# A windowed-attention transformer on eight cores: softmax moved into eight exponentials per unit, norms kept by token, loads and orders rearranged

## The chip, the cores and the metric

One Trainium2 chip, all 8 cores, one program. Each core works on its own part of the batch and no core waits for another. Time is device microseconds of the slowest core. The engines named below are TensorE (PE, its weight loads are PEld), VectorE (DVE), ScalarE (ACT), GpSimd (POOL) and SyncE (SP), which issues all DMA.

## The reference, cut to what matters

The input is four sequences of 512 tokens of width 128. A six-layer stack of windowed attention and feed-forward runs twice (before and after one small full attention), always on a layer-normed input.

```python
x = x + 0.5 * stack(_layernorm(x))      # 6 layers, below
x = x + attention(_layernorm(x))        # one full attention, width 128
x = x + 0.5 * stack(_layernorm(x))

# one layer of the stack: 16 heads of 64, windows of 32 tokens
q, k, v = split(shift_tokens(x) @ Wqkv)
q = l2norm(q) * qs ; k = l2norm(k) * ksc     # per token and head
q, k = rotary(q), rotary(k)
sim = q @ k2.T * 8                            # k2: own window and the one before
attn = softmax(where(mask, -max, sim))
x = x + (attn @ v2) @ Wo
xn = layernorm(shift_tokens(x)) * g + b
x = x + (a * gelu(gate)) @ W2 + b2            # a, gate = split(xn @ W1 + b1)
```

A core holds one batch's 512 tokens as 128 features by 512 columns.

## The kernel before, in words

**Steps and units.** `plan` cuts the work into 24 steps: two runs of the stack, six layers each, two chunks of tokens per layer. In the first run a chunk has 256 tokens. In the second run the first chunk has 256 or 224 tokens and the second has 128. Each step has four units, one for every group of four heads (`GROUPS`), so there are 96 units: 72 with two tiles of 128 tokens (`TL` is 2), 24 with one. A step needs the result `Z` of the step two before it, the same chunk a layer earlier.

**A unit** passes through every engine. PE projects keys and queries (L499 to L502, full-rate split of fp32 into a high and a low part). ACT squares them out of PSUM (L856). DVE multiplies them with the rotary tables (L1115), POOL adds the two products (L1344, L1351). For the norms, PE sums the squares into rows of 32 (`lengths`, L449), DVE clamps (L1160), ACT takes Ln and Exp as a first guess (L880, L883), DVE refines by one Newton step (L1014 to L1019), and PE spreads the keys' inverse norms back over the features (`spread_keys`, L439). DVE scales the keys (L1140) and SP lays them into `khat` with four DMAs (L384). PE then forms the scores in PSUM (L562 adds the mask, L573 the products). Softmax is: DVE row maxima (L1097) and subtraction into `probs` (L1105), POOL times the queries' inverse norm (L1329, which needs the norms turned by DVE, L1177), one Exp of ACT on the whole tile (L874), DVE sums (L1071) and reciprocals (L1074), POOL times the reciprocal (L1336). DVE transposes in blocks of 32 (L1083). The blocks are copied into a banded matrix `band`: own-window blocks by ACT for three of the four row quarters (`place_own`, L834) and by DVE for the first (L1151, `PLACED_TOO` is 1), previous-window blocks by ACT (`place_past`, L845 to L850). PE multiplies `band` with the values (L598), ACT saves (L811), PE projects to the output (L611).

**Once a step** come the centring, the variance (L449), its root, the spread of the root (L439), the two halves of the feed-forward (L653), Gelu by ACT between two table loads (L917, L922, L924), the way down (L680), and `Z` (L1220). ACT and DVE then form the next step's input `xs` (L785, L794, L1035).

**What sets the order.** Every engine runs in the order in which its `body` lists the work, with `unit(work, u - k)` and `step(work, n - k)` for units and steps some places back; waits are counts on semaphores. Nothing is scheduled at run time, so an engine that waits holds all behind it. At the start SP loads everything in one row, and ACT and POOL split all six weight parts into high and low before the first unit.

## Time and profile before

| | us |
|---|---|
| median of 3 runs | 1051.88 (1048.24 to 1053.08) |
| the profiled execution | 1049.13 |
| its span on the slowest core, core 3 | 1047.3 |
| spans of the eight cores | 1038.1 to 1047.3 |
| PE busy in that span | 891.7 (85%) |
| DVE busy | 759.2 (72%) |
| ACT busy | 734.9 (70%) |
| POOL busy | 483.3 (46%) |

A busy time is the union of an engine's instructions. PE's matmuls are pipelined, so the time of one is longer than what it adds in a row of like ones: such a row is read by its start and its whole length in the timeline. For the other engines the mean of one is close to what one costs, less an overlap where the instruction reads PSUM. The profiled execution spends 1.8 us outside the span.

### The profile page before, as it was taken

The numbers are of one execution on the slowest core, as the hardware profiler recorded it, in microseconds if no ns is written. First come the engines' busy times: TensorE is split into PE (matmuls) and PEld (weight loads), VectorE is DVE, ScalarE is ACT, GpSimd is POOL, SyncE is SP. The second block draws the span as 40 slices with busy tenths as digits, with TensorE's granted clock in tenths as the row PEclk, the third lists the DMA queues.
The fourth block names the chain that finished last, engine by engine and source line by source line (L and its number), as shares of the span: only waits on it lengthen the run. The fifth ranks groups of instructions, "written<-read, shape, count | busy, mean of one in ns | idle before, by whom it ended". The sixth has DMA issues, their size and how long they took to land.

```text
span 1047.3 us, 35793 instructions; the slowest of 8 cores (1038.1 to 1047.3 us)
## 1 busy us (share of the span) xinstructions
PE 891.7 (85%) x13808; PEld 721.9 (69%) x13808; DVE 759.2 (72%) x1861; ACT 734.9 (70%) x1744; POOL 483.3 (46%) x463
## 2 busy tenths in 40 slices
PE   2789989999999999999767689898888998999985
PEld 1677767777777777777644467777777776777774
DVE  2688878888888888888524486786886876867861
ACT  2468768878788787777633257787778876777763
POOL 4355536446546556545400154555544544554420
PEclk9889999999999999999868689999999999989995
DMA  8131132123113113213400013231131131131100
GB/s 248 24 100 43 49 94 56 46 69 82 39 44 99 53 42 97 60 32 100 144 0 1 8 36 85 56 97 43 41 101 51 39 91 52 40 103 42 40 14 10
DMA packets 71639, 64.68 MB, mean 62 GB/s; under 512 B 33584, under 2 KB 59952, under 8 KB 71216
## 3 DMA queue, kind: packets, MB, share of 16 engines
q1 hardware_dynamic: 71472, 62.40, 21.4%
q8 instruction: 112, 1.84, 0.8%
q14 instruction: 55, 0.45, 0.2%
HBM read 37.67 MB, written 0.18 MB: 36 GB/s over the span
## 4 chain that ended last, share of the span: by engine, by line
PE 32%; ACT 20%; DVE 16%; issue 15%; DMA 8%; SPq 5%; POOL 3%; DVEq 0%; ACTq 0%; POOLq 0%
DMA khat<-k_normed 7%; ACT band L850 5%; PE psum L653 5%; PE psum L439 5%; SPq L384 4%; ACT band L834 4%; PE psum L573 3%; PE psum L449 3%; DVE q_terms L1115 3%; PE psum L598 3%; PE psum L680 3%; DVE row_sum L1071 2%; ACT squares L856 2%; PE psum L499 1%; ACT probs L874 1%
## 5 line engine op out<-in xcount | busy, mean ns | idle before, releaser
L1329 POOL TENSOR_TENSOR probs<-probs,inv_q 128x512 f32<-128x512 f32 (+1 forms) x96 | 91.0, 948 | 209.7 <-DVE probs L1105 209.7
L1336 POOL TENSOR_TENSOR probs<-probs,inv_sum 128x512 f32<-128x512 f32 (+1 forms) x96 | 89.8, 936 | 182.9 <-DVE inv_sum L1074 182.9
L1351 POOL TENSOR_TENSOR q_rotated<-q_terms 128x512 f32<-128x512 f32 (+2 forms) x96 | 106.8, 1113 | 110.0 <-DVE q_terms L1115 109.3
L834 ACT ACTIVATE band<-probs_t 32x256 f32<-32x256 f32 (+1 forms) x288 | 109.3, 380 | 45.3 <-DVE probs_t L1083 41.2
L499 PE MATMUL psum<-xs,wqk_split 128*128 128x256 f32 (+2 forms) x384 | 123.8, 322 | 18.1 <-POOL wv_split L1315 11.9
L1115 DVE SCALAR_TENSOR_TENSOR k_terms<-psum,vecs,rotary 128x512 f32<-128x512 f32 (+2 forms) x192 | 118.6, 659 | 19.4 <-ACT squares L856 19.3
L573 PE MATMUL psum<-khat,q_rotated 64*32 64x128 f32 x5216 | 102.5, 281 | 35.3 <-DMA khat<-k_normed 31.6
L439 PEld LDWEIGHTS psum<-inv_rows,row_sel 128*128 128x128 f32 x768 | 97.4, 195 | 33.5 <-DVE inv_rows L1019 29.8
L502 PE MATMUL psum<-xs,wqk_split 128*128 128x256 f32 (+2 forms) x384 | 113.3, 295 | 6.3 <-DVE xs L1035 6.3
L1115 DVE SCALAR_TENSOR_TENSOR q_terms<-psum,vecs,rotary 128x512 f32<-128x512 f32 (+2 forms) x192 | 118.0, 656 | 0.7 <-ACT squares L856 0.4
L856 ACT ACTIVATE squares<-psum 128x512 f32<-128x512 f32 (+2 forms) x192 | 96.4, 523 | 31.1 <-PE psum L502 29.9
L439 PE MATMUL psum<-inv_rows,row_sel 128*128 128x64 f32 (+1 forms) x768 | 103.2, 278 | 16.3 <-DVE inv_rows L1019 16.3
L573 PEld LDWEIGHTS psum<-khat,q_rotated 64*32 64x32 f32 x5216 | 76.2, 108 | 55.1 <-issue 39.6
L1344 POOL TENSOR_TENSOR k_rotated<-k_terms 128x512 f32<-128x512 f32 (+2 forms) x96 | 106.4, 1108 | 16.5 <-DVE k_terms L1115 15.7
L850 ACT ACTIVATE band<-probs_t 32x256 f32<-32x256 f32 (+1 forms) x288 | 109.5, 380 | 3.4
L598 PE MATMUL psum<-band,V 128*64 128x128 f32 (+2 forms) x1344 | 109.2, 297 | 2.8 <-ACT band L850 0.4
L500 PE MATMUL psum<-xs,wqk_split 128*128 128x256 f32 (+2 forms) x384 | 111.2, 290 | 0.0
L611 PE MATMUL psum<-heads_out,wo 128*128 128x256 f32 (+2 forms) x384 | 97.9, 382 | 3.3 <-ACT heads_out L811 3.3
L880 ACT ACTIVATE log_norm<-norm 128x128 f32<-128x128 f32 (+1 forms) x96 | 28.4, 296 | 97.0 <-DVE norm L1160 95.5
L499 PEld LDWEIGHTS psum<-xs,wqk_split 128*128 128x128 f32 x384 | 77.5, 202 | 26.6 <-issue 24.3
L598 PEld LDWEIGHTS psum<-band,V 128*64 128x64 f32 x1344 | 80.8, 141 | 15.5 <-ACT band L850 7.9
L1071 DVE TENSOR_REDUCE row_sum<-probs 128x8 f32<-128x512 f32 (+1 forms) x96 | 59.2, 616 | 35.5 <-ACT probs L874 34.9
(134 smaller groups left out, 1978.5 us busy)
## 6 DMA issues: line engine op xcount, KB each, us to landing
khat<-k_normed SPq DMA_DIRECT2D x208, 64.0 KB, 2.0
wqk<-w_qk_dram SPq DMA_DIRECT2D x48, 256.0 KB, 3.5
wv<-w_v_dram SPq DMA_DIRECT2D x12, 512.0 KB, 5.2
wo<-w_o_dram SPq DMA_DIRECT2D x12, 512.0 KB, 5.0
khat<-k_normed SPq DMA_DIRECT2D x80, 56.0 KB, 2.0
rotary<-rot_dram SPq DMA_DIRECT2D x2, 2048.0 KB, 10.8
w<-w_dram SPq DMA_DIRECT2D x12, 341.0 KB, 3.7
khat<-khat SPq DMA_DIRECT2D x48, 64.0 KB, 2.6
```

The source lines that it names most:

```text
L439: last = mm(by_window[:, 0:tiles_of(q), q, :], row_sel[:, q, :], rows[:, 0:tiles_of(q) * WIN], start=True, stop=True)
L499: mm(out, high, xs[:, 0, 0:TOK[n]], start=True, stop=False)
L500: mm(out, low, xs[:, 0, 0:TOK[n]], start=False, stop=False)
L502: last = mm(out, high, xs[:, 1, 0:TOK[n]], start=False, stop=True)
L573: last = mm(bank.rearrange("p (i j s) -> p i j s", i=2, s=2 * WIN)[:, :, j, :], q_rotated[rows, w % 2, ab, WIN * i:WIN * (i + 1)], khat[ro ...
L598: last = mm(p_heads[rows_out[hh], pair, P * j:P * j + wide], V[:, m % 3, j, feats[hh]], band[:, j, 2 * pair + hh, 0:wide], start=(j == 0 a ...
L834: last = run(band[rows, 0:nj, :, WIN * q:WIN * (q + 1)].rearrange("p j h t -> p h j t"), by_head(w)[rows, :, 0:nj, 1, :], ACT.Copy)
L850: last = run(band[WIN * (q - 1):WIN * q, 0:nj, :, WIN * q:WIN * (q + 1)].rearrange("p j h t -> p h j t"), by_head(w)[rows, :, 0:nj, 0, :], ...
L856: run(squares[:, qk, :, 0:TOK[w // GROUPS]], bank[:, :, 0:TOK[w // GROUPS]], ACT.Square).then_inc(squared, 1)
L1115: last = v.scalar_tensor_tensor(out=dst[:, half::2, 0:TOK[n]], in0=src[:, half, 0:TOK[n]].unsqueeze(1).to_broadcast([P, 2, TOK[n]]), scala ...
L1344: tt(k_rotated[:, :, 0:t], k_terms[:, 0::2, 0:t], k_terms[:, 1::2, 0:t], ALU.add).then_inc(k_rot, 1)
L1351: tt(q_rotated[:, w % 2, :, 0:t], q_terms[:, 0::2, 0:t], q_terms[:, 1::2, 0:t], ALU.add).then_inc(q_rot, 1)
```

## The change

**Softmax.** Subtraction, the scaling by POOL, DVE's sums and the turning of the norms are gone. DVE takes negated maxima and multiplies them by the queries' inverse norms (`scale_max`, 128x8). ACT then reads the scores from PSUM and writes exp(score x norm - max x norm), with the norm as its scale operand, the product as its bias operand, and the row sum as a second output. Scale and bias are one number per partition, so one instruction covers one head of one tile, 64 columns: eight in a unit of two tiles, four in a unit of one, 672 in all. `probs` has two buffers. The next scores in PSUM now wait for the exponentials.

**Norms by token.** POOL adds the two halves of the squares (two instructions, 128x256 each); PE sums them with the squares as weights and four columns of `head_sel` as the moving side; norms are then 128x16 where they were 128x128. The spread back is eight matmuls with 32 columns of weights. The once-a-step variance and its spread follow the same pattern, and so do the three big layer norms, which also run in two halves.

**Places.** All four own-window blocks are copied by DVE; ACT keeps the previous-window blocks.

**Start.** The loads are put in another order, the rotary table is loaded in halves, the two last weight parts are split later, and the order lists of all five engines are written anew.

```diff
-PLACED_TOO = 1
+PLACED_TOO = WPT
 KEY_SET = GH * 16
+NORMS = 2 * CTL * GH
...
-            for dst, src in ((X[:], x_t), (row_sel[:].rearrange("p q m -> p (q m)"), spread_sel)):
-                sp.dma_start(dst, src).then_inc(state_in, 16)
-            for dst, src in ((vecs[:], vec), (head_sel[:], sel), (identity[:], ident), (mask_in, mask),
-                             (role[:], roles), (attn_w[:].rearrange("p a m -> p (a m)"), a_w)):
+            for c in range(2):
+                sp.dma_start(X[:, chunk(c)], x_t[:, chunk(c)]).then_inc(state_in[c], 16)
+            sp.dma_start(identity[:], ident).then_inc(consts_in, 16)
+            load_layer(0, 0)
+            for dst, src in ((vecs[:], vec), (head_sel[:], sel)):
                 sp.dma_start(dst, src).then_inc(consts_in, 16)
-            sp.dma_start(rotary[:], rot).then_inc(consts_in, 16)
-            for part in (0, 1, V_LOAD, 2, 3, O_LOAD, UP_LOAD, DOWN_LOAD):
+            sp.dma_start(rotary[:, :, chunk(0)], rot[:, :, chunk(0)]).then_inc(rot_first[0], 16)
+            load_layer(0, 1)
+            sp.dma_start(mask_in, mask).then_inc(mask_loaded, 16)
+            for part in (V_LOAD, 2, 3):
                 load_layer(0, part)
+            sp.dma_start(rotary[:, :, chunk(1)], rot[:, :, chunk(1)]).then_inc(rot_first[1], 16)
+            for part in (O_LOAD, UP_LOAD, DOWN_LOAD):
+                load_layer(0, part)
+            for dst, src in ((role[:], roles), (attn_w[:].rearrange("p a m -> p (a m)"), a_w)):
+                sp.dma_start(dst, src).then_inc(late_in, 16)
...
+            def sum_by_token(sums, part, t):
+
+                for j in range(-(-t // P)):
+                    m = min(P, t - P * j)
+                    last = mm(sums[0:m, j:j + 1], part[:, P * j:P * j + m], mean_w[:, 0:1], start=True, stop=True)
...
             def lengths(w):
 
-                pe.wait_ge(squared, 2 * w + 2)
-
-                need(pe, clamped, w)
+                n = w // GROUPS
                 need(pe, k_norm, w)
-                tl = TL[w // GROUPS]
-                for qk in range(2):
-                    last = sum_to_rows(pL[:, qk * CTL * WIN:(qk * CTL + tl) * WIN], head_sel[:],
-                                       [squares[:, qk, half, :] for half in range(2)], tl)
+                for a in range(2):
+                    pe.wait_ge(sq_added, 2 * w + 1 + a)
+                    for j in range(TL[n]):
+                        m = rows_in(n, j)
+                        last = mm(pL[0:m, 1 - a, j, :], square_sums[:, 1 - a, P * j:P * j + m], head_sel[:, 0:GH],
+                                  start=True, stop=True)
                 last.then_inc(summed, 1)
 
             def spread_keys(w):
 
+                n = w // GROUPS
+                if w == 0:
+                    pe.wait_ge(identity_scaled, 1)
                 pe.wait_ge(rooted, w + 1)
-                need(pe, k_norm, w)
-                spread(inv_rows[:, 1, :], p_ksp, lambda q: with_window(w // GROUPS, q)).then_inc(spread_k, 1)
+                for j in range(TL[n]):
+                    m = rows_in(n, j)
+                    for h in range(GH):
+                        last = mm(p_ksp[HALF * h:HALF * (h + 1), P * j:P * j + m],
+                                  inv_norm[0:m, w % 2, 1, j, h:h + 1].to_broadcast([m, HALF]), scaled_identity[0:m, 0:m],
+                                  start=True, stop=True, skip_group_check=True)
+                last.then_inc(spread_k, 1)
...
-            def place_own(w):
-
-                m = w // GROUPS
-                act.wait_ge(transposed, w + 1)
-                need(act, valued, w)
-                for q in range(PLACED_TOO, min(WPT, WINS[m])):
-                    rows, nj = slice(WIN * q, WIN * (q + 1)), with_window(m, q)
-                    last = run(band[rows, 0:nj, :, WIN * q:WIN * (q + 1)].rearrange("p j h t -> p h j t"),
-                               by_head(w)[rows, :, 0:nj, 1, :], ACT.Copy)
-                last.then_inc(placed, 1)
...
             def exponentials(w):
 
-                act.wait_ge(scaled, w + 1)
-                used = TL[w // GROUPS] * GH
-                run(probs[:, 0:used, :], probs[:, 0:used, :], ACT.Exp, scale=QK_SCALE * ROOT_UP).then_inc(expd, 1)
+                tl = TL[w // GROUPS]
+                act.wait_ge(biased, w + 1)
+                need(act, transposed, w - 1)
+                need(act, sums_inverted, w - 1)
+                for h in range(GH):
+                    for j in range(tl):
+                        r = tl * h + j
+                        last = run(probs[:, w % 2, r, :], score_rows(w)[:, r // (2 * tl), r % (2 * tl), :], ACT.Exp,
+                                   bias=exp_bias[:, w % 2, r:r + 1], scale=inv_norm[:, w % 2, 0, j, h:h + 1],
+                                   accum_out=row_sum[:, w % 2, r:r + 1])
+                last.then_inc(expd, 1)
...
-            def sum_rows(w):
+            def invert_sums(w):
 
                 used = TL[w // GROUPS] * GH
                 dve.wait_ge(expd, w + 1)
-                v.reduce_sum(row_sum[:, 0:used], probs[:, 0:used, :], AX_X).then_inc(rows_summed, 1)
-                dve.wait_ge(rows_summed, w + 1)
-                need(dve, normed, w)
-                v.reciprocal(inv_sum[:, 0:used], row_sum[:, 0:used]).then_inc(sums_inverted, 1)
+                need(dve, normed, w - 1)
+                v.reciprocal(inv_sum[:, w % 2, 0:used], row_sum[:, w % 2, 0:used]).then_inc(sums_inverted, 1)
...
+            def maxima(w):
 
                 used = TL[w // GROUPS] * GH
-                by_bank = lambda rows: rows[:, 0:used].rearrange("p (b r) -> p b r", b=2)
-                return pS[:, :, 0:used * WIN].rearrange("p b (r s) -> p b r s", s=2 * WIN), used, by_bank
-
-            def maxima(w):
-
-                banks, used, by_bank = scores_of(w)
                 dve.wait_ge(scored, w + 1)
-                need(dve, shifted, w)
-                v.reduce_max(by_bank(row_max), banks, AX_X).then_inc(maxed, 1)
-
-            def subtract_max(w):
-
-                banks, used, by_bank = scores_of(w)
+                need(dve, biased, w - 1)
+                v.tensor_reduce(row_max[:, w % 2, 0:used].rearrange("p (b r) -> p b r", b=2), score_rows(w), AX_X, ALU.max,
+                                negate=True).then_inc(maxed, 1)
+
+            def scale_max(w):
+
+                tl = TL[w // GROUPS]
+                by_head = lambda rows: rows[:, w % 2, 0:tl * GH].rearrange("p (h j) -> p h j", h=GH)
                 dve.wait_ge(maxed, w + 1)
-
-                need(dve, transposed, w)
-                v.tensor_tensor(probs[:, 0:used, :].rearrange("p (b r) s -> p b r s", b=2), banks,
-                                by_bank(row_max).unsqueeze(3).to_broadcast([P, 2, used // 2, 2 * WIN]),
-                                ALU.subtract).then_inc(shifted, 1)
+                dve.wait_ge(rooted, w + 1)
+                need(dve, expd, w - 1)
+                v.tensor_tensor(by_head(exp_bias), by_head(row_max),
+                                inv_norm[:, w % 2, 0, 0:tl, :].rearrange("p j h -> p h j"), ALU.mult).then_inc(biased, 1)
...
-            def scale_scores(w):
-
-                tl = TL[w // GROUPS]
-                pool.wait_ge(shifted, w + 1)
-                pool.wait_ge(q_turned, w + 1)
-                by_head = probs[:, 0:tl * GH, :].rearrange("p (h j) s -> p h j s", h=GH)
-                inv = inv_q[:, w % 2, 0:tl, 0:GH].rearrange("p j h -> p h j")
-                tt(by_head, by_head, inv.unsqueeze(3).to_broadcast([P, GH, tl, 2 * WIN]),
-                   ALU.mult).then_inc(scaled, 1)
+            def add_squares(w, qk):
+
+                t = TOK[w // GROUPS]
+                need(pool, summed, w)
+                tt(square_sums[:, qk, 0:t], squares[:, qk, 0, 0:t], squares[:, qk, 1, 0:t], ALU.add).then_inc(sq_added, 1)
+
+            def add_key_squares(w):
+
+                pool.wait_ge(squared, 2 * w + 1)
+                add_squares(w, 1)
+
+            def add_query_squares(w):
+
+                pool.wait_ge(squared, 2 * w + 2)
+                add_squares(w, 0)
...
             for buf in (khat, band, band_past):
                 nc.gpsimd.memset(buf[:], 0.0).then_inc(cleared, 1)
             pool.wait_ge(cleared, CLEARED)
-            for part in SPLIT_ORDER:
+            for part in SPLIT_IN_SLOT[1]:
                 split_low(0, part)
```

**ACT, in a step of the first run, from the first squares behind the input to the second exponentials after them.** Before:

```order
L856 ACTIVATE squares<-psum 128x512 x2
L821 ACTIVATE V<-psum 128x512
L880 ACTIVATE log_norm<-norm 128x128
L883 ACTIVATE psum<-log_norm 128x128
L834 ACTIVATE band<-probs_t 32x4x2x32 x3
L811 ACTIVATE heads_out<-psum 128x512
L845 ACTIVATE band_past<-probs_t 32x128
L847 ACTIVATE band<-probs_t 32x4x32
L850 ACTIVATE band<-probs_t 32x4x2x32 x3
L856 ACTIVATE squares<-psum 128x512
L804 ACTIVATE wqk_split<-wqk 128x512
```

After:

```order
L884 ACTIVATE squares<-psum 128x512
L848 ACTIVATE heads_out<-psum 128x512
L884 ACTIVATE squares<-psum 128x512
L907 ACTIVATE probs,row_sum<-psum,exp_bias,inv_norm 128x64 x8
L841 ACTIVATE wqk_split<-wqk 128x512
L917 ACTIVATE log_norm<-norm 128x16
L920 ACTIVATE psum<-log_norm 128x16
L884 ACTIVATE squares<-psum 128x512
L848 ACTIVATE heads_out<-psum 128x512
L860 ACTIVATE V<-psum 128x512
```

The single Exp (L874) is a block of eight (L907), placed ahead of the weight split, the copies L834 are gone, and the norms' Ln and Exp have 16 columns.

**PE, around the feed-forward of a step of the first run (L653 and L680 before, L681 and L708 after).** Before:

```order
L449 MATMUL psum<-squares,head_sel 32x64 x16
L562 MATMUL psum<-mask,identity 128x256 x2
L573 MATMUL psum<-khat,q_rotated 32x2x64 x32
L653 MATMUL psum<-ln_aff,w 128x256 x2
L653 MATMUL psum<-ln_aff,w 85x256
L653 MATMUL psum<-ln_aff,w 128x256 x2
L653 MATMUL psum<-ln_aff,w 85x256
L680 MATMUL psum<-hidden,w 128x256 x3
L439 MATMUL psum<-inv_rows,row_sel 128x2x32 x4
L611 MATMUL psum<-heads_out,wo 128x256 x2
```

After:

```order
L563 MATMUL psum<-head_sel,square_sums 128x4 x4
L681 MATMUL psum<-ln_aff,w 128x256 x2
L681 MATMUL psum<-ln_aff,w 85x256
L681 MATMUL psum<-ln_aff,w 128x256 x2
L681 MATMUL psum<-ln_aff,w 85x256
L708 MATMUL psum<-hidden,w 128x256 x3
L590 MATMUL psum<-mask,identity 128x256 x2
L601 MATMUL psum<-khat,q_rotated 32x2x64 x32
L576 MATMUL psum<-scaled_identity,inv_norm 32x128 x8
```

The sixteen small matmuls of the sum are four, with the squares as weights, and the four of the spread are eight. A unit's scores stood ahead of the feed-forward and now stand behind it, between the way down and the next projections; the output projection (L611) that stood there is elsewhere.

**SP, the first loads of the program.** Before:

```order
L356 DMA X<-x_t_dram 128x512
L356 DMA row_sel<-spread_sel_dram 128x512
L359 DMA vecs<-vec_dram 128x78
L359 DMA head_sel<-sel_dram 128x32
L359 DMA identity<-ident_dram 128x128
L359 DMA V<-mask_dram 128x1536
L359 DMA role<-roles_dram 128x2
L359 DMA attn_w<-a_w_dram 128x640
L360 DMA rotary<-rot_dram 128x4096
L345 DMA wqk<-w_qk_dram 128x512 x2
L347 DMA wv<-w_v_dram 128x1024
```

After:

```order
L365 DMA X<-x_t_dram 128x256 x2
L366 DMA identity<-ident_dram 128x128
L354 DMA wqk<-w_qk_dram 128x512
L369 DMA vecs<-vec_dram 128x78
L369 DMA head_sel<-sel_dram 128x32
L370 DMA rotary<-rot_dram 128x8x256
L354 DMA wqk<-w_qk_dram 128x512
L372 DMA V<-mask_dram 128x1536
L356 DMA wv<-w_v_dram 128x1024
L354 DMA wqk<-w_qk_dram 128x512 x2
```

The first weight part (`wqk`) stood behind nine loads, all of the rotary table among them; it now stands behind three, and only half of the table stands ahead of the values' weights (`wv`).

## Rows read from the trace of the kernel before

**Rows 1.** The page, busy time, share of the span and instructions.

```profile
PE 891.7 (85%) x13808; PEld 721.9 (69%) x13808; DVE 759.2 (72%) x1861; ACT 734.9 (70%) x1744; POOL 483.3 (46%) x463
```

**Rows 2.** Stretches: busy us of PE, PEld, DVE, ACT, POOL (instructions); clock, DMA.

```profile
65.00:505.00 440.00, 403.18 (x6758) 327.26 (x6758) 364.94 (x812) 350.98 (x789) 240.85 (x208) 1.00 0.25 67
640.00:1000.00 360.00, 322.02 (x5280) 269.24 (x5278) 276.00 (x776) 278.31 (x716) 177.26 (x193) 0.97 0.21 59
```

**Rows 3.** Timeline of DVE, four of the 24 writes of Z: start, length.

```profile
101.91 0.48 DVE L1220 SCALAR_TENSOR_TENSOR Z<-psum,vecs,Z_mid 128x256 f32<-128x256 f32 x1 [0.35 <-PE psum L680]
...
509.21 0.49 DVE L1220 SCALAR_TENSOR_TENSOR Z<-psum,vecs,Z_mid 128x256 f32<-128x256 f32 x1 [0.34 <-PE psum L680]
...
661.70 0.48 DVE L1220 SCALAR_TENSOR_TENSOR Z<-psum,vecs,Z_mid 128x256 f32<-128x256 f32 x1 [0.61 <-PE psum L680]
...
1017.39 0.45 DVE L1220 SCALAR_TENSOR_TENSOR Z<-psum,vecs,Z_mid 128x224 f32<-128x224 f32 x1 [0.52 <-PE psum L680]
```

**Rows 4.** The page, the chain that ended last, by engine.

```profile
PE 32%; ACT 20%; DVE 16%; issue 15%; DMA 8%; SPq 5%; POOL 3%; DVEq 0%; ACTq 0%; POOLq 0%
```

**Rows 5.** The page, costliest groups: busy, mean ns, idle before and its releaser.

```profile
L573 PE MATMUL psum<-khat,q_rotated 64*32 64x128 f32 x5216 | 102.5, 281 | 35.3 <-DMA khat<-k_normed 31.6
```

**Rows 6.** Groups by form of ACT: count, busy us, mean ns.

```profile
L834 ACT ACTIVATE band<-probs_t 32x256 f32<-32x256 f32 x196 | 81.1, 414 | 34.4 <-DVE probs_t L1083 31.4
...
L874 ACT ACTIVATE probs<-probs 128x512 f32<-128x512 f32 x72 | 45.1, 626 | 16.6 <-POOL probs L1329 15.8
...
L834 ACT ACTIVATE band<-probs_t 32x128 f32<-32x128 f32 x92 | 28.2, 306 | 10.9 <-DVE probs_t L1083 9.8
...
L899 ACT ACTIVATE centred<-psum,vecs 128x256 f32<-128x256 f32 x13 | 6.2, 475 | 5.5 <-PE psum L623 5.2
...
L750 ACT ACTIVATE ln_log<-psum,eps 128x64 f32<-128x64 f32 x18 | 5.7, 316 | 5.8 <-PE psum L449 5.8
...
L893 ACT ACTIVATE ln_sq<-psum 128x256 f32<-128x256 f32 x13 | 4.9, 375 | 0.0
...
L791 ACT ACTIVATE xs<-Z 64x32 fp32r<-64x32 f32 x1 | 0.2, 209 | 0.0
```

**Rows 7.** Timeline of ACT, three Gelus in a row.

```profile
223.09 1.19 ACT L922 ACTIVATE gate<-psum,vecs 128x256 f32<-128x256 f32 x3 [1.31 <-PE psum L653]
```

**Rows 8.** Groups by form of DVE.

```profile
L1071 DVE TENSOR_REDUCE row_sum<-probs 128x8 f32<-128x512 f32 x72 | 49.2, 683 | 25.3 <-ACT probs L874 24.7
L1105 DVE TENSOR_TENSOR probs<-psum,row_max 128x512 f32<-128x512 f32 x72 | 49.1, 682 | 0.8
...
L1151 DVE COPY band<-probs_t 32x256 f32<-32x256 f32 x72 | 24.1, 335 | 0.6
```

**Rows 9.** Groups by form of POOL.

```profile
L1329 POOL TENSOR_TENSOR probs<-probs,inv_q 128x512 f32<-128x512 f32 x72 | 76.3, 1060 | 156.2 <-DVE probs L1105 156.2
...
L1344 POOL TENSOR_TENSOR k_rotated<-k_terms 128x256 f32<-128x256 f32 x24 | 17.5, 727 | 3.1 <-DVE k_terms L1115 3.0
```

**Rows 10.** Timeline of PE in the first run, three rows of matmuls.

```profile
141.54 1.00 PE L439 MATMUL psum<-inv_rows,row_sel 128*128 128x64 f32 x8
...
147.30 0.69 PE L449 MATMUL psum<-squares,head_sel 128*32 128x64 f32 x32
...
157.49 1.31 PE L598 MATMUL psum<-band,V 128*64 128x160 f32 x16
```

**Rows 11.** The start: first 25 us; first weight split; first sum of squares.

```profile
0.00:25.00 25.00, 5.57 (x20) 2.98 (x20) 6.32 (x16) 6.85 (x12) 11.64 (x12) 1.00 0.84 260
...
18.07 1.24 ACT L804 ACTIVATE wqk_split<-wqk 128x512 fp32r<-128x512 f32 x2 [8.93 <-DMA wqk<-w_qk_dram]
...
30.63 1.03 PE L449 MATMUL psum<-squares,head_sel 128*32 128x64 f32 x32
```

**Rows 12.** Chain in order of time: the layer norm before the full attention.

```profile
548.01 1.14 PE psum L455 x2
...
555.97 2.07 PE psum L464 x2
```

529 lines of the change are left out of this document (279 added, 250 removed).

## The prediction, on record before the changed kernel ran

> **What bounds the kernel now.** I read the page's busy shares first [rows 1]: PE 85%, DVE 72%, ACT 70%, POOL 46%. Shares over the whole span mix a start, a middle and an end that starve every engine, so I read the two steady stretches next [rows 2]. From 65 to 505 us, in the first run of the stack, PE is busy 403.2 of 440 us (91.6%), DVE 83%, ACT 351.0 (80%), POOL 55%. From 640 to 1000 us, in the second run, PE has 322.0 of 360 (89.4%) and ACT 278.3 (77%). The writes of Z give the pace [rows 3]: ten steps from 101.91 to 509.21 us are 40.7 us each, and five pairs of a long and a short step from 661.70 to 1017.39 are 71.1 us each. So a step of the first run holds 37.3 us of PE and 32.5 us of ACT, and a pair of the second 63.6 us of PE and 55.0 of ACT. PE is the bound, with 3.4 us of holes in a step. The chain that ended last says the same with more spread: PE 32%, ACT 20%, DVE 16%, 15% issue, DMA 8% [rows 4]. One kind of hole has a name: PE waits 31.6 us in all for the keys' DMA ahead of the scores [rows 5].
>
> The question for this change is therefore what ACT becomes, because it is the engine that takes on work while it is the second or third busiest, and 7.5 us a step is all that separates it from the pace.
>
> **ACT: what goes.** Three copies of own-window blocks per unit at 0.414 us, or 0.306 in the short units, 109.3 us in all (81.1 + 28.2) [rows 6]. One Exp of 0.626 [rows 6] in each of 72 units, and some 0.41 in 24: 55 us. The norms' Ln and Exp shrink from 128 columns to 16. The two sizes of the copies give the price of a column, (414 - 306) / 128 = 0.84 ns, so each loses 0.09 us: 0.19 per long unit, 0.08 per short one, 16 us. Together 180 us.
>
> **ACT: what comes.** 672 exponentials of 64 columns from PSUM, with a scale and a bias operand and a row sum. No row shows one. Its parts can be priced: Ln from PSUM with a bias operand, 64 columns, is 0.316 us; a scale operand adds 0.475 - 0.375 = 0.10 (same source and columns, with and without it) [rows 6]; so 0.416 alone. In a row, three Gelus from PSUM with bias take 1.19 us instead of 3 x 0.475, an overlap of 0.12 each [rows 7], so 0.30 to 0.31 in a block of eight. The row sum is the unknown. Below, it costs nothing (it could not be less: no other work of the same instruction goes away with it). Above, it costs as much as the smallest instruction ACT has, 0.209 us [rows 6], and it also ends the overlap of its neighbours: 0.416 + 0.209 = 0.62. I take 0.10 on top of 0.31, as if the write of the sum only ended the overlap. That is **c = 0.41 us** for one, between 0.31 and 0.62, nearer the low end because the row of Gelus shows that operands do not end the overlap. The Trainium skill (ScalarE: Activation LUTs, What ACT_TABLE_LOAD costs) gives 186 ns + 0.833 per column, 93 for each operand of one number per partition and 93 of overlap, an estimate of 0.33 before the row sum; by it c would be 0.43, ACT's step below 38.1, and the forecast 7 us later.
>
> A step of the first run then needs of ACT 32.5 - 4 x (1.24 + 0.63 + 0.19) + 32c = 24.3 + 32c: **37.4 us at 0.41** (34.2 at 0.31, 44.1 at 0.62). A pair of the second run needs 41.2 + 48c: 60.9 us (56.1, 71.0). The whole is 735 - 180 + 276 = 831 us, 79% of the old span.
>
> **PE: small moves.** The sum of squares was 32 hardware passes in 0.69 us; it becomes 8 passes with full weights and 4 moving columns. Eight passes with full weights take 1.00 us in the spread of key norms [rows 10], so I take +0.3 per unit. That spread becomes 16 passes with 32 columns of weights and 128 moving. They lie between 16/32 of 0.69 = 0.35 and 1.31, sixteen passes with 64 columns of weights [rows 10]; I take 0.65, nearer the first because four column groups can run at once there too: -0.35. The once-a-step variance and root lose about 0.6 us a step by the same rates. So PE goes from 37.3 to 36.5 us a step, and from 63.6 to 62.4 a pair. The changed sum loads full weights for four columns of work, and the eight passes cost what weight loads cost, 0.125 us each by the spread. The Trainium skill (TensorE: Matmul & The Clock Gate, LDWEIGHTS) puts a weight load at its columns / 1.2 ns, an estimate of 0.107 us here; by it PE would be 0.6 us a step and 0.9 a pair lower, and where PE is the bound, in the second run, the five pairs would end 5 us earlier.
>
> **DVE and POOL are not on the path.** DVE loses the subtraction (0.682) and the sums (0.683) and gains three block copies (0.335 each) [rows 8], and its norm steps shrink: from 83% to below 80%. POOL loses a scaling of 1.06 and gains two additions of 0.73 [rows 9]: from 55% to 59%. If their cover went, DVE's 1.0 us of copies would show in the heads' start.
>
> **New waits.** Scores in PSUM were free for the next unit after maxima and subtraction, 1.35 us; now after maxima, a tiny multiply and eight exponentials, some 4.4 us, of a unit's 10.2. PE has projections queued behind the scores. DVE's reciprocal waits for the last exponential, with the next clamp, root and transpose queued behind; the two products ahead of it hide most. Against that, softmax as a chain loses 0.68 + 1.06 + 0.63 + 0.68 and two hops and gains 8c = 3.3: about level. The own blocks' copies now run beside the previous ones', 1.2 us less. The keys' norms gain a POOL addition, 0.7, and lose 0.5 in smaller DVE and ACT steps. Where nothing overlaps, four times (two fills, two drains), I count 1 to 1.5 us each: 5.
>
> **The start.** 18.07 us pass until the first weight part has landed, with DMA at 260 GB/s, and 30.63 until the first sum of squares [rows 11]. Ahead of and with that part stand 4.12 MB (by the columns in the order), 15.8 us at that rate, so 2.2 us are latency. In the changed program ACT's first squares stand behind the splits of `wv`; up to it are 3.27 MB, 12.6 + 2.2 = 14.8 us. Two splits of 0.62 [rows 11], POOL's last low part (1.1 to 1.3, the 1.06 of rows 9 being a like one) and two additions (1.5) give 18.7, with the hops between them 20. That is **-10.5 us**. The layer norm between the runs takes 8.0 us from its mean to the first matmul on its result [rows 12]; with halves that overlap and sums of 2 columns where there were 128, 6.2: -3.5 for two.
>
> **The sum.** PE as the bound filled 91.6% of a step. With ACT as the bound at 37.4 and PE right behind at 36.5, I take 93% of ACT: 40.2 us, 0.5 less than before, -5 over ten steps. In the second run PE stays the bound: 62.4 / 0.895 = 69.7, 1.4 less per pair, -6 with five pairs (one of them shared with a fill). -10.5 - 3.5 - 5 - 5 - 6 = **-30 us**: the span goes to 1017.3, the execution to 1019.1. The profiled execution lies 2.75 us below the median of the runs, so I forecast **1022 us**.
>
> **Rival 1, the holes close too.** Softmax passes through fewer engines, and the new orders could put the keys' DMA ahead in time. If PE's 31.6 us behind that DMA fall to a few, and ACT at c = 0.31 leaves room, another 27 us go: 995 us. For it: the DMA wait is the largest named hole. Against it: ACT at 92% has little slack to be on time.
>
> **Rival 2, ACT is the new bound and the kernel is slower.** The place is the block of eight exponentials. At 95% filled, ACT's step is (24.3 + 32c) / 0.95, and it eats up the -25 us of everything else when a step reaches 43.2 us, at c = 0.52. At c = 0.55, two thirds of the way to the upper bound, a step is 44.1, ten are +34, a pair is 67.6 / 0.95 = 71.2, level: 1052 + 34 - 19 = **1067 us**. For it: 672 instructions that are nearly all fixed cost, on an engine that was not idle. Against: the parts that rows price sum to 0.31.
>
> **Rival 4, copies and POOL get in each other's way.** Four copies a unit on DVE run while POOL is busy 59% of the time. If a copy had to wait for a POOL instruction that is under way, it would wait 0.59 x 0.53 = 0.31 us on average, 1.25 a unit: DVE would stand at 92% like ACT, a step at some 41.5 us and a pair at 72: 1045. The rows speak against it: 0.335 for 256 columns is half of 0.683 for 512 [rows 8], so the copies of before show no such waits. The Trainium skill (SBUF — State Buffer, Who interferes with whom) says that a DVE copy in a two-port mode and GpSimd exclude each other.
>
> **Rival 3, nothing measurable.** ACT at c = 0.51 to 0.53 makes steps slower by what the start gives: 1047 to 1057.
>
> **Chances.** Forecast (1003 to 1047) 0.44, rival 1 0.21, rival 2 0.21, rival 3 0.09, rival 4 0.05. About 0.5% is what a measurement of this kernel can tell from no change. So faster 0.70, same 0.09, slower 0.21. Faster is the forecast, rival 1 and rival 4. The range takes in rival 1 with 5 us for its own spread, and rival 2 up to c = 0.55; c = 0.62 would give 1052 - 19 + 57 + 18 = 1108, and that tail is left out with the part of rival 2 above its middle: 990 to 1065.
>
> **What would show it.** Right: first sum of squares near 20 us; a row of eight L907 near 3.3 us; ACT at 79 to 82% of the span and 92% in the first run; the L834 group gone; a step at 40 us and a pair at 70. Wrong: ACT below 90% with a step under 39 (rival 1), or a block of L907 over 4 us and PE idle behind it (rival 2). Sums of L563 far from 1.0 us a unit would mis-size PE.

## The result and the profile after

The changed kernel takes **1044.97 us** (median of 16 runs, 1034.95 to 1061.82) beside 1050.89 for the kernel before in the same session. Five of its 16 runs fell in a slower state that the kernel before has as well, and the ratio is taken without such runs: 0.9927, with a 95% interval of 0.9898 to 0.9956. That is faster by 0.7%, where 2.75% was forecast. The sign was right and the time lies in the range, but three quarters of the gain are missing. The profiled execution takes 1043.92 us, 5.2 less than that of before.

The page of the changed kernel: busy time, the chain that ended last, and five of the costliest groups (busy time, mean ns of one, idle time before it and its releaser).

```profile
PE 887.1 (85%) x11774; PEld 713.9 (69%) x11774; DVE 701.5 (67%) x1973; ACT 819.4 (79%) x2713; POOL 511.2 (49%) x559
...
issue 31%; POOL 20%; PE 18%; DVE 14%; ACT 14%; DMA 1%; SPq 0%; DVEq 0%; POOLq 0%; ACTq 0%
...
L907 ACT ACTIVATE probs<-psum,exp_bias,inv_norm 128x64 f32<-128x64 f32 x672 | 263.2, 409 | 6.2 <-DVE exp_bias L1156 4.4
L907 ACT ACTIVATION_READ_ACCUMULATOR probs<-psum,exp_bias,inv_norm 128x1 f32 x672 | 140.2, 209 | 0.0
...
L563 PE MATMUL psum<-head_sel,square_sums 128*128 128x4 f32 (+1 forms) x672 | 94.8, 253 | 34.5 <-POOL square_sums L1374 34.2
...
L601 PE MATMUL psum<-khat,q_rotated 64*32 64x128 f32 x5216 | 104.5, 286 | 3.4 <-DMA khat<-k_normed 3.3
L1129 DVE RECIPROCAL inv_sum<-row_sum 128x8 f32<-128x8 f32 (+1 forms) x96 | 18.9, 197 | 112.5 <-ACT probs L907 112.5
```

Beside [rows 1], ACT rose from 70 to 79% as forecast, and PE stayed at 85%. What matters is in the last column. PE's wait for the keys' DMA, 31.6 us in [rows 5], is 3.3 now; a wait of 34.2 for the sums of squares has taken its place. DVE waits 112.5 us for the exponentials. In the chain that ended last PE fell from 32% [rows 4] to 18%, and POOL and issue hold half of it.

The steady first run of the stack on the slowest core (core 1), and below it on core 2, which is more like the other six: length, then busy time of PE, PEld, DVE, ACT and POOL, the granted clock, the DMA share and GB/s.

```profile
95.00:518.60 423.60, 378.45 (x5465) 305.60 (x5463) 311.92 (x790) 369.10 (x1213) 234.58 (x230) 0.97 0.23 63
```

```profile
95.00:508.00 413.00, 369.13 (x5482) 300.28 (x5482) 311.94 (x791) 366.30 (x1210) 234.80 (x230) 0.99 0.25 68
```

The writes of Z on core 1, the same four as in [rows 3]:

```profile
95.57 0.48 DVE L1272 SCALAR_TENSOR_TENSOR Z<-psum,vecs,Z_mid 128x256 f32<-128x256 f32 x1 [0.94 <-PE psum L708]
...
518.61 0.49 DVE L1272 SCALAR_TENSOR_TENSOR Z<-psum,vecs,Z_mid 128x256 f32<-128x256 f32 x1 [0.94 <-PE psum L708]
...
666.33 0.48 DVE L1272 SCALAR_TENSOR_TENSOR Z<-psum,vecs,Z_mid 128x256 f32<-128x256 f32 x1 [0.94 <-PE psum L708]
...
1013.07 0.45 DVE L1272 SCALAR_TENSOR_TENSOR Z<-psum,vecs,Z_mid 128x224 f32<-128x224 f32 x1 [0.85 <-PE psum L708]
```

Core 1 alone would say 42.3 us for a step of the first run (40.7 before). But the other seven cores need 41.0 to 41.4, and in the kernel before all eight need 40.3 to 40.7. So I take the writes of Z of all eight cores. As a mean over the cores, before and after:

| from the start to | before | after | moved | forecast |
|---|---|---|---|---|
| first write of Z | 100.5 | 92.8 | -7.7 | -10.5 |
| eleventh (ten steps of the first run) | +404.2 | +413.9 | **+9.7** | **-5** |
| twelfth | +36.8 | +37.0 | +0.2 | |
| thirteenth (drain, layer norms, full attention, fill) | +113.0 | +108.0 | -5.0 | -3.5, and most of -5 |
| twenty-third (five pairs) | +357.0 | +348.8 | -8.2 | -6 |
| last | +26.6 | +26.6 | 0.0 | |

That is -11.0 for the mean core. Another 6 us are lost because the span of the slowest core is 11.9 us longer than the mean of the eight in the profiled execution after, and 5.9 before. The one line of the table that goes against the forecast is the first run of the stack: 14.7 us away.

The cores differ by their granted clock. Between the first and the eleventh write of Z it is full on core 5 all along, and a step takes 41.0 us there. On the other seven it falls to half, from 2.4 to 1.2 GHz, for 3.4 to 27.3 us in all; core 1 has the 27.3 us and the 42.3 us a step. One such fall on core 1 (windows, then the row of the feed-forward's first matmuls in it and the same row in the next step, at full clock):

```profile
341.00:344.90 3.90, 2.72 (x21) 2.17 (x17) 3.31 (x7) 3.77 (x8) 3.23 (x4) 1.00 0.59 156
344.90:348.30 3.40, 3.40 (x9) 2.19 (x8) 1.50 (x4) 2.89 (x6) 2.87 (x3) 0.50 0.15 55
...
342.54 1.21 PE L563 MATMUL psum<-head_sel,square_sums 128*128 128x4 f32 x8 [1.16 <-POOL square_sums L1374]
343.75 4.36 PE L681 MATMUL psum<-ln_aff,w 128*128 128x256 f32 x12
...
385.24 1.20 PE L563 MATMUL psum<-head_sel,square_sums 128*128 128x4 f32 x8 [1.27 <-POOL square_sums L1374]
386.44 2.83 PE L681 MATMUL psum<-ln_aff,w 128*128 128x256 f32 x12
```

The row takes 4.36 us instead of 2.83. PE had waited about 1.2 us for the sums of squares ahead of both rows, so that wait alone does not decide whether the clock falls; what does is not shown.

Two stretches at PE that answer to [rows 11, 12]: the first sum of squares at the start, and the layer norm between the runs from its mean (L470) to the first matmul on its result (L482).

```profile
22.52 1.87 PE L563 MATMUL psum<-head_sel,square_sums 128*128 128x4 f32 x8 [0.28 <-POOL square_sums L1374]
...
557.49 1.13 PE L470 MATMUL psum<-X,mean_w 128*128 128x256 f32 x4 [1.31 <-DVE X L1332]
...
563.67 2.07 PE L482 MATMUL psum<-Z,attn_w 128*128 128x512 f32 x2 [0.52 <-DVE Z L1068]
```

Finally one turn of the softmax in the changed kernel, from one unit's exponentials to the next unit's: first DVE, then POOL, then ACT (start, length, instruction, idle time before it). I call the exponentials of one unit its **block**.

```profile
290.88 0.41 DVE L1234 TENSOR_TENSOR Z_mid<-Z,psum 128x256 f32<-128x256 f32 x1
292.29 0.20 DVE L1129 RECIPROCAL inv_sum<-row_sum 128x8 f32<-128x8 f32 x1 [1.00 <-ACT probs L907]
...
293.65 0.71 DVE L1138 STREAM_TRANSPOSE probs_t<-probs 128x512 f32<-128x512 f32 x1 [1.10 <-POOL probs L1390]
...
294.74 0.68 DVE L1146 TENSOR_REDUCE row_max<-psum 128x8 f32<-128x512 f32 x1
295.46 0.17 DVE L1156 TENSOR_TENSOR exp_bias<-row_max,inv_norm 128x8 f32<-128x8 f32 x1
295.55 1.17 DVE L1205 COPY band<-probs_t 32x256 f32<-32x256 f32 x4
```

```profile
292.57 1.04 POOL L1390 TENSOR_TENSOR probs<-probs,inv_sum 128x512 f32<-128x512 f32 x1 [1.12 <-DVE inv_sum L1129]
```

```profile
289.03 0.41 ACT L907 ACTIVATE probs<-psum,exp_bias,inv_norm 128x64 f32<-128x64 f32 x1
289.34 0.19 ACT L907 ACTIVATION_READ_ACCUMULATOR probs<-psum,exp_bias,inv_norm 128x1 f32 x1
289.43 0.40 ACT L907 ACTIVATE probs<-psum,exp_bias,inv_norm 128x64 f32<-128x64 f32 x1
...
294.71 1.27 ACT L878 ACTIVATE band<-probs_t 32x256 f32<-32x256 f32 x3
...
296.50 0.39 ACT L907 ACTIVATE probs<-psum,exp_bias,inv_norm 128x64 f32<-128x64 f32 x1
```

No engine is idle for long here, and yet the turn is serial: block (289.03 to 292.26), inverse, normalisation on POOL, transpose; then the past copies on ACT (to 295.98) and two short instructions of the layer norm; then the next block, after 7.47 us. Maxima and bias run beside the copies on DVE, and the bias is ready at 295.63, 0.87 us ahead of the block. That is the rule: over the first run the bias is ready 0.6 to 1.4 us (means of the four places in a step) ahead of the block, and every block starts as soon as ACT has ended the instruction ahead of it. The kernel before took 7.4 us for its shortest turn, with other parts in it: a subtraction (0.68), a scaling on POOL (1.06), one exponential (0.63) and a row sum (0.68) [rows 6, 8, 9], 3.05 us, where now a block of 3.1 us stands. But subtraction and scaling ran beside ACT's copies there (the scaled scores were ready 0.6 to 2.3 us ahead of the exponential, means of the four places), so the two sums are not the same stretch of the chain; the next section cuts it finer.

### The profile page after: what moved, and what is told of

Read it like the earlier page. It is cut to its first block, busy times and chain, and to the rows that moved or that the text cites. A ratio compares the mean times of both kernels' runs of the same rounds, so it can differ in the third digit from the quotient of the medians.

```text
span 1042.1 us, 32817 instructions; the slowest of 8 cores (1021.7 to 1042.1 us)
## 1 busy us (share of the span) xinstructions
PE 887.1 (85%) x11774; PEld 713.9 (69%) x11774; DVE 701.5 (67%) x1973; ACT 819.4 (79%) x2713; POOL 511.2 (49%) x559
## 4 chain that ended last, share of the span: by engine, by line
issue 31%; POOL 20%; PE 18%; DVE 14%; ACT 14%; DMA 1%; SPq 0%; DVEq 0%; POOLq 0%; ACTq 0%
ACT probs L907 7%; PE psum L681 5%; POOL k_rotated L1398 4%; POOL q_rotated L1405 4%; POOL probs L1390 4%; POOL square_sums L1374 4%; DVE band L1205 4%; PE psum L708 3%; POOL wqk_split L1363 3%; PE psum L563 2%; DVE k_terms L1167 2%; ACT squares L884 2%; ACT band L878 2%; PE psum L520 1%; DMA wv<-w_v_dram 1%
## 5 line engine op out<-in xcount | busy, mean ns | idle before, releaser
L1374 POOL TENSOR_TENSOR square_sums<-squares 128x256 f32<-128x256 f32 (+2 forms) x192 | 122.6, 648 | 405.8 <-ACT squares L884 405.1
L907 ACT ACTIVATE probs<-psum,exp_bias,inv_norm 128x64 f32<-128x64 f32 x672 | 263.2, 409 | 6.2 <-DVE exp_bias L1156 4.4
L907 ACT ACTIVATION_READ_ACCUMULATOR probs<-psum,exp_bias,inv_norm 128x1 f32 x672 | 140.2, 209 | 0.0
L517 PE MATMUL psum<-xs,wqk_split 128*128 128x256 f32 (+2 forms) x384 | 126.0, 328 | 5.8 <-ACT xs L829 3.5
L563 PEld LDWEIGHTS psum<-head_sel,square_sums 128*128 128x128 f32 (+1 forms) x672 | 91.6, 197 | 51.8 <-issue 28.6
L520 PE MATMUL psum<-xs,wqk_split 128*128 128x256 f32 (+2 forms) x384 | 114.3, 298 | 12.7 <-DVE xs L1092 12.7
L563 PE MATMUL psum<-head_sel,square_sums 128*128 128x4 f32 (+1 forms) x672 | 94.8, 253 | 34.5 <-POOL square_sums L1374 34.2
L878 ACT ACTIVATE band<-probs_t 32x256 f32<-32x256 f32 (+1 forms) x288 | 110.0, 382 | 3.4
L518 PE MATMUL psum<-xs,wqk_split 128*128 128x256 f32 (+2 forms) x384 | 112.1, 292 | 0.0
L1205 DVE COPY band<-probs_t 32x256 f32<-32x256 f32 (+1 forms) x384 | 107.3, 279 | 6.5
L1129 DVE RECIPROCAL inv_sum<-row_sum 128x8 f32<-128x8 f32 (+1 forms) x96 | 18.9, 197 | 112.5 <-ACT probs L907 112.5
L639 PE MATMUL psum<-heads_out,wo 128*128 128x256 f32 (+2 forms) x384 | 93.1, 376 | 0.0
```

The costliest lines, as they stand in the source:

```text
L517: mm(out, high, xs[:, 0, 0:TOK[n]], start=True, stop=False)
L520: last = mm(out, high, xs[:, 1, 0:TOK[n]], start=False, stop=True)
L563: last = mm(pL[0:m, 1 - a, j, :], square_sums[:, 1 - a, P * j:P * j + m], head_sel[:, 0:GH], start=True, stop=True)
L878: last = run(band[WIN * (q - 1):WIN * q, 0:nj, :, WIN * q:WIN * (q + 1)].rearrange("p j h t -> p h j t"), by_head(w)[rows, :, 0:nj, 0, :], ...
L907: last = run(probs[:, w % 2, r, :], score_rows(w)[:, r // (2 * tl), r % (2 * tl), :], ACT.Exp, bias=exp_bias[:, w % 2, r:r + 1], scale=inv ...
L1205: last = v.tensor_copy(band[rows, 0:nj, :, WIN * q:WIN * (q + 1)].rearrange("p j h t -> p h j t"), by_head[:, :, 0:nj, 1, :])
```

## How a step is cut into five pieces

In every run here, four blocks lie between two writes of Z. The pieces are: from Z to the first block, from block to block three times, and from the last block to Z. Their mean lengths in us (starts read from the timelines of ACT and DVE between 110 and 470 us, on cores 0, 2, 3, 4 and 7, 24 to 40 steps for each kernel) tell more than any busy share. The order lists differ between the kernels, so from before to after only the sum of the pieces is like for like; the experiments differ from the changed kernel by one edit, and there each piece can be compared. The last columns are the time that ACT and PE were not busy in a step, the median of the eight cores, for the runs up to e10.

```
                     Z-b1   b1-b2  b2-b3  b3-b4  b4-Z    step    ACT idle  PE idle
before                3.10  10.95   7.38   9.17   9.97   40.58    7.91      3.25
after                 5.39   7.90   9.63   7.51  10.96   41.39    4.55      4.46
e1_no_sum             5.44   7.16   9.21   6.79   9.83   38.42    4.52      2.17
e2_block_late         5.38   7.88   9.60   9.09  10.57   42.52    5.27      4.89
e3_input_first        5.27   7.89   9.62   7.50  10.67   40.96    4.26      4.28
e5_act_places         5.99   9.17  11.04   8.95  11.86   47.01    4.98      7.70
e6_dve_sums           5.38   7.80   9.60   7.50  10.38   40.65    6.59      3.91
e7_block_mid          5.43   7.89   9.62  10.64   7.54   41.12    4.14      4.66
e8_norm_twice         5.39   8.66  10.75   8.56  10.81   44.16    7.41      5.41
e9_short_split        5.39   7.81   9.62   7.50  10.71   41.04    5.34      4.44
e10_before_short      3.10  10.62   7.43   8.82   9.95   39.92    8.41      2.61
e12_norm_after        5.39   7.88  10.80   7.53  11.18   42.79
e13_chain_first       5.39   7.88   8.74  11.10  12.13   45.23
e15_ff_block          3.21  12.92   9.58   7.51  10.60   43.81
e16_sums_mid          5.39   7.80   9.62  10.64   7.52   40.97
```

Part of these differences is the granted clock. The same steps on all eight cores, between 92 and 500 us, sorted by whether the clock was full throughout (number of steps, piece 5, step):

```
                     full clock             with a fall
before               70    9.92   40.34      2    9.82   43.26
after                49   10.61   41.07     19   12.12   42.55
e1_no_sum            72    9.83   38.43      0
e2_block_late        16    9.27   41.35     55   10.82   42.83
e5_act_places        16   10.56   45.44     48   12.12   47.28
e6_dve_sums          57   10.01   40.25     15   11.56   42.04
e7_block_mid         50    7.48   41.08     21    7.72   41.60
e8_norm_twice        13   10.64   43.71     59   10.95   44.37
e9_short_split       62   10.60   40.92      6   12.18   42.88
e10_before_short     76    9.91   39.66      4    9.83   42.40
e12_norm_after       25   10.57   42.12     47   11.86   43.38
e13_chain_first       3   10.79   43.76     63   12.17   45.35
e15_ff_block          0                     66   10.62   43.89
```

In the changed kernel all 19 falls lie in piece 5, and a step with one is 1.5 us longer. At full clock the step is 0.73 us longer than before; in the mean of all steps it is 0.97. So about a quarter of what the first run lost is the clock.

The three turns between blocks, cut once more at the end of the transpose (steps at full clock):

```
                    block to end of transpose    from there to the next block
before                5.01   4.33   3.69            5.83   3.05   5.39
after                 5.31   5.87   5.31            2.60   3.78   2.19
e1_no_sum             4.58   5.32   4.58            2.58   3.92   2.20
e5_act_places         5.31   5.87   5.31            3.89   5.08   3.43
e6_dve_sums           5.30   5.85   5.30            2.48   3.71   2.21
e8_norm_twice         6.31   6.70   6.31            2.39   3.81   2.18
```

Each edit below changes the part in which its work stands, by about that work, and leaves the other part alone to within 0.2 us. In e6 the sum leaves ACT and comes back on DVE within the same part, and that part stays.

## The experiments

Ratios are to the kernel before, with 95% intervals; microseconds over or under the changed kernel are the difference of its ratio from that of e0, 0.9924, times 1050.9. The changed kernel itself, repeated in the first group:

> The changed kernel itself, to stand beside the others of this group. Ratio to the kernel before 0.993 (0.989 to 0.996). The granted clock of the slowest core should again be lower than that of the fastest, and the slowest core should not always be the same one.

It gave 0.9924 (0.9897 to 0.9951). Its slowest core is core 7, at a mean clock of 0.920, and its fastest core 1, at 0.937.

**Row sums left out (e1).**

```diff
-                                   bias=..., scale=..., accum_out=row_sum[:, w % 2, r:r + 1])
+                                   bias=..., scale=...)
```

> The 672 row sums that ride on the exponentials are left out (the sums are set once to 1, so the probabilities aren't normalised); the instructions on the other engines stay. The trace of the changed kernel has a second instruction for each (reading the accumulator, 209 ns on average), and a block of eight takes 3.1 us. Theory 1, the chain: the time hangs on the one block of eight in each step that stands ahead of the last unit's squares on ScalarE, and the other three blocks lie beside TensorE's work. A block should shrink by 0.6 to 1.3 us, so the time falls by 0.6 to 1.3 us a step, 13 to 27 us over 21 steps (ratio to before 0.965 to 0.98). Rival, ScalarE's load: each of 84 blocks counts, 0.6 to 1.3 us each, 50 to 105 us (ratio 0.90 to 0.945). If neither counts, ratio 0.99.

0.9323 (0.9290 to 0.9356), 63 us less. The block shrank from 3.1 to 2.46 us, so the row sum had cost 0.08 to 0.09 us an exponential:

```profile
PE 863.8 (88%) x11774; PEld 699.7 (72%) x11774; DVE 701.0 (72%) x1974; ACT 756.7 (77%) x2041; POOL 511.5 (52%) x559
...
270.24 2.46 ACT L907 ACTIVATE probs<-psum,exp_bias,inv_norm 128x64 f32<-128x64 f32 x8
```

ACT lost 62.7 us of busy time and the span 64.8. My theory of one bad place (13 to 27 us) fell. It looked as if ACT's load had become the bound, one to one. But pieces 2 and 4 shrank by some 0.7 us each, about what one block had lost, which a serial chain does too. And part of the 63 us is the granted clock: no step of its first run has a fall, and at full clock a step is 2.6 us shorter, which is four times what a block lost. Both readings were open.

**The block of u-3 behind the squares (e2), or behind the affine step (e7).**

In both, DVE's `invert_sums(u - 3)` follows behind `key_products(u - 1)`, and POOL's `normalise_probs` of the same unit behind `rotate_keys(u - 1)`. On ACT, e2:

```diff
-                unit(exponentials, u - 3)
                 unit(square_keys, u - 1)
                 unit(square_queries, u - 1)
+                unit(exponentials, u - 3)
```

and e7:

```diff
-                unit(exponentials, u - 3)
                 unit(square_keys, u - 1)
...
                 step(affine, n - 2)
+                unit(exponentials, u - 3)
                 step(gates, n - 2)
```

> Order alone: on ScalarE the exponentials of unit u-3 stand behind the squares of unit u-1 instead of ahead of them, on VectorE the inverse sums of u-3 behind the products of u-1, on GpSimd the normalisation of u-3 behind both rotations of u-1. Theory 1: TensorE's wait of 1.3 us for the sums of squares in each step's feed-forward part goes, the sums of squares come up to 3 us sooner, and the time falls by 1 to 2 us a step, 20 to 40 us (ratio to before 0.955 to 0.975), less what the values of u-3, now 1.3 us later, cost the heads behind them. Rival, ScalarE's load: the same work in another order, so at most 0.3 us a step (ratio 0.988 to 0.996).

> As the run with the block behind the squares, but behind the affine step as well, so that it stands where ScalarE waits for the feed-forward's first matmuls. The run before it lost because TensorE then waited 35 us in all for the affine step behind the block. If the place of this one block matters at all, this is the good one: 0.3 to 1.5 us a step, ratio 0.965 to 0.985. If ScalarE's load is all that counts: 0.988 to 0.997. If the heads of u-3, now 2 us later, wait for it: 1.0 to 1.01.

e2 gave 1.0084 (1.0055 to 1.0112), 17 us more: PE now waits for the affine step behind the block, and the granted clock falls in 55 of 71 steps (19 of 68 in the changed kernel). At full clock a step is only 0.3 us longer; most of the loss comes with the falls.

```profile
L681 PE MATMUL psum<-ln_aff,w 128*128 128x256 f32 (+5 forms) x288 | 86.1, 469 | 34.7 <-ACT ln_aff L950 34.7
```

(2.3 us in the changed kernel.) e7 avoids that and gave 0.9967 (0.9937 to 0.9998). In its row of the table piece 4 grows by 3.1 us and piece 5 shrinks by 3.4: the block moved, the step did not (41.08 us for 41.07 at full clock).

**The low input first (e3).** On DVE, `low_input(n)` ahead of `place_own(u - 3)`.

> Order alone: on VectorE the low half of the next step's input stands ahead of the four copies of own probabilities of unit u-3. Theory 1: TensorE's first projection of each step waited 0.7 us for it, behind 1.2 us of copies: 0.3 to 0.7 us a step, 6 to 15 us (ratio to before 0.979 to 0.988). Rival: the copies then come 0.7 us later, the heads of u-3 wait for them, and nothing is won (ratio 0.99 to 1.0).

0.9932 (0.9905 to 0.9958), nothing: it was not what the step waited for.

**The old order of loads (e4).**

```diff
 X, identity
-load_layer(0, 0)
 vecs, head_sel
-rotary first half; load_layer(0, 1); mask; wv and parts 2, 3; rotary second half; ...
+mask; role; attn_w; both rotary halves
+load_layer(0, ...) for all parts
```

> The loads at the start are put back in their old order (all constants, the mask, the attention's weights and the rotary table ahead of the stack's weights); nothing else. The first step's start should come later by what the new order had won, 8 us at the first sum of squares (30.6 us in the kernel before, 22.5 in the changed one), and the rest should shift by as much: ratio to before 0.998 to 1.003, 6 to 10 us over the changed kernel. Rival: the first run takes the delay up, since the load of ScalarE and not the start sets it: under 3 us.

0.9995 (0.9957 to 1.0034), 7 us more. The first write of Z comes at 100.3 us for 92.0 (medians of the cores), and nothing takes the delay up. The new order of loads is worth about all that the changed kernel gains.

**Own copies back on ACT (e5).**

```diff
-PLACED_TOO = WPT
+PLACED_TOO = 1
...
+                unit(place_own, u - 3)
                 unit(place_past, u - 3)
```

> Three of the four copies of own probabilities per unit go back from VectorE to ScalarE (288 copies; 196 of them took 414 ns and 92 took 306 ns in the kernel before, 109 us), the rest of the change stays. Theory now, after the run without row sums moved the time by 65 us for 62 us less of ScalarE's work: ScalarE's work counts one to one although its share is 79%, so the time rises by 70 to 109 us, less what VectorE's shorter chain gives back (84 us of its copies are gone): ratio to before 1.05 to 1.09. Rival, the chain through VectorE counts as much as ScalarE's load: within 20 us of the changed kernel (0.985 to 1.01).

1.0984 (1.0932 to 1.1036), 111 us more for 109 us of copies:

```profile
L873 ACT ACTIVATE band<-probs_t 32x256 f32<-32x256 f32 x196 | 81.1, 414 | 21.7 <-DVE probs_t L1153 19.2
...
L873 ACT ACTIVATE band<-probs_t 32x128 f32<-32x128 f32 x92 | 28.2, 307 | 3.8 <-DVE probs_t L1153 2.6
```

Again near one to one, and again in every piece that turns from block to block. At full clock a step costs 4.4 us more for 5.0 us of copies; the rest comes with falls of the clock, in 48 of 64 steps. But these copies stand on ACT between the transpose and the next block, so they are in the turn as well.

**Row sums on DVE (e6), and with the input first (e11).**

```diff
+                v.reduce_sum(row_sum[:, w % 2, 0:used], probs[:, w % 2, 0:used, :], AX_X).then_inc(rows_summed, 1)
+                dve.wait_ge(rows_summed, w + 1)
                 v.reciprocal(inv_sum[:, w % 2, 0:used], row_sum[:, w % 2, 0:used]).then_inc(sums_inverted, 1)
```

> The row sums go back to VectorE as one reduction per unit (683 ns for 512 columns in the kernel before), the exponentials lose their accumulator read (eight in 2.46 us in place of 3.1). ScalarE 62 us less, VectorE 57 us more (67% to 74%), and the chain from exponentials to normalisation is 0.65 us shorter on ScalarE and 0.6 us longer on VectorE. If ScalarE's load is what counts: 980 to 1000 us, ratio to before 0.935 to 0.955. If the chain from scores to heads counts, whichever engine it is on: as the changed kernel, 0.985 to 1.0.

> A version to beat both: row sums on VectorE (that run gave 0.975), and the low half of the next input ahead of the copies of own probabilities, since VectorE is now busier (33.9 us a step) and its 1.2 us of copies stand ahead of the next step's first projection. If VectorE's order counts there: 0.3 to 0.7 us a step, ratio 0.962 to 0.972; if not, 0.973 to 0.98.

e6 gave 0.9746 (0.9681 to 0.9811) and e11 0.9738 (0.9708 to 0.9767), 1022.83 us. The two do not differ beyond their intervals. They are the best version, 19 us under the changed kernel and 2.6% under the one before. But ACT has lost as much work as in e1, and the gain is 19 us instead of 63. The sum that it was relieved of came back into the same turn on another engine:

```profile
L1128 DVE TENSOR_REDUCE row_sum<-probs 128x8 f32<-128x512 f32 x72 | 49.4, 686 | 52.2 <-ACT probs L907 51.6
```

Pieces 2, 3 and 4 are as in the changed kernel to 0.1 us. Only the last shrinks, by 0.6 (at full clock too), where the shorter block stands ahead of the squares on ACT. So ACT's load alone is not what sets the step.

**Work in the turn, and the same work outside it (e8, e9, e10, e12).** e8: POOL normalises twice, first into a spare tile. e12: the extra work stands behind the real normalisation. e9 and e10: ACT's later weight splits copy 64 columns of 512, in the changed kernel and in the one before.

e8:

```diff
+                tt(spare[:, 0:used, :], probs[...], inv_sum[...], ALU.mult)
                 tt(probs[...], probs[...], inv_sum[...], ALU.mult).then_inc(normed, 1)
```

e12:

```diff
                 tt(probs[...], probs[...], inv_sum[...], ALU.mult).then_inc(normed, 1)
+                need(pool, spared, w)
+                tt(spare[:, 0:used, :], spare_in[...], spare_in[...], ALU.mult).then_inc(spared, 1)
```

e9 and e10:

```diff
-                run(split_part(part)[:, 0, :], raw_part(part), ACT.Copy).then_inc(w_high, 1)
+                used = slice(0, 64) if k else slice(0, None)
+                run(split_part(part)[:, 0, used], raw_part(part)[:, used], ACT.Copy).then_inc(w_high, 1)
```

> In the changed kernel GpSimd does each unit's normalisation twice, the first time into a spare tile that nobody reads: 0.94 us more in the chain from exponentials to heads of each of 96 units, and none on ScalarE or VectorE; GpSimd is busy half the time. If the serial chain of a unit sets the step: as much per unit as ScalarE's 0.75 us did when the row sums went, so up to 0.94 us a unit, 60 to 90 us (ratio to before 1.05 to 1.08). If ScalarE's load sets it: 0 to 15 us (0.992 to 1.007).

> In the changed kernel ScalarE's splits of all weights but the first layer's copy 64 of their 512 columns (so later layers work with wrong weights); nothing of the attention's chain is in these 66 instructions of 0.63 us, and each should shrink by 0.3 to 0.4 us, 20 to 26 us of ScalarE's work in all. If ScalarE's load counts one to one: 18 to 26 us less (ratio to before 0.968 to 0.976). If the serial chain of a unit counts: under 8 us (0.985 to 0.993).

> The same short splits in the kernel before, where ScalarE idled 7.9 us a step in the first run (4.5 in the changed kernel). If the bound moved to ScalarE only with the change: within 6 us of the kernel before (0.994 to 1.0). If ScalarE was bounding before too: 18 to 26 us less (0.975 to 0.983).

> The same 0.94 us of extra work on GpSimd per unit as in the run with the normalisation done twice (that one took 56 us more than the changed kernel), but behind the real normalisation instead of ahead of it, so that the transposes and copies of the unit don't wait for it; only what stands behind it in GpSimd's order does (rotations, squares). If the serial chain of each unit, from exponentials through the normalisation to the transpose ahead of the next unit's maxima, sets the step: 0 to 20 us over the changed kernel (ratio to before 0.99 to 1.012). If it is GpSimd's order or load that the run showed: again 40 to 60 us (1.03 to 1.05).

e8: 1.0460 (1.0424 to 1.0496), 56 us more, on an engine that is busy 49% of the time. The three pieces from block to block grow by 0.76, 1.12 and 1.05 us, the two others by none. e12, with the same 90 us of POOL work: 1.0187 (1.0155 to 1.0218), 28 us more. It left pieces 2 and 4 alone and lengthened only piece 3. The work itself:

```profile
L1394 POOL TENSOR_TENSOR spare<-spare_in 128x512 f32<-128x512 f32 (+1 forms) x96 | 89.8, 935 | 0.0
L1391 POOL TENSOR_TENSOR probs<-probs,inv_sum 128x512 f32<-128x512 f32 (+1 forms) x96 | 89.8, 935 | 89.2 <-DVE inv_sum L1130 88.4
```

I had allowed e12 20 us at most if the turn was all; it took 28, so POOL's order behind the turn counts too, half as much. At full clock a step is 1.05 us longer for 3.7 us of POOL's work (e8: 2.6 us), and 47 of 72 steps have a fall of the clock. e9: 0.9859 (0.9827 to 0.9892), 7 us less for some 25 us less of ACT's work (66 splits, 0.26 us for 0.63). e10: 0.9914 (0.9885 to 0.9943), 9 us less. That missed what I expected of either case, and says that the kernel before reacted to ACT at least as much as the changed one: the bound did not move to ACT. At full clock the splits, 1.1 us a step, are worth 0.15 us in e9 and 0.7 in e10. The rest of what e9 won goes with fewer falls, 6 in 68 steps instead of 19.

**Orders that favour the turn (e13, e14, e15), and e16.** e13: on DVE maxima and bias of u ahead of `place_own(u - 1)`, on ACT the block of u ahead of `save_values(u - 1)`. e14 is e13 with the sums on DVE. e15, on e6: the block of u-2 ahead of the squares of u, and DVE's order to match. e16 is e7 on e6.

e13 on DVE, then on ACT, and e15 on ACT:

```diff
                 unit(maxima, u)
+                unit(scale_max, u)
+                unit(place_own, u - 1)
...
+                unit(exponentials, u)
                 unit(save_values, u - 1)
-                unit(exponentials, u)
```

```diff
                 unit(place_past, u - 3)
+                unit(exponentials, u - 2)
                 unit(square_keys, u)
```

> Order alone, once a step: on VectorE the maxima and the biases of unit u stand ahead of the own copies of u-1 and of the keys of u+1 (now 1.2 and 0.7 us ahead of them), and on ScalarE the exponentials of u ahead of saving the heads' output of u-1. The block of u should start 0.6 to 0.8 us sooner. If the serial chain counts: 0.3 to 0.8 us a step, 6 to 17 us (ratio to before 0.976 to 0.988). If the heads, whose copies now come 1.3 us later, take it back: 0.99 to 1.0.

> The same order with the row sums on VectorE (alone 0.975), the candidate to beat both. If the serial chain counts: 0.958 to 0.97; if the copies take it back: 0.973 to 0.98.

> On the version with the row sums on VectorE (40.6 us a step, 0.975): the first block after the write of Z, 5.4 us behind it in all runs so far, is brought forward: on ScalarE ahead of the squares of unit u, on VectorE the low input, maxima and biases ahead of the copies of u-3 and the keys of u-1. The block should start 3 us behind Z instead of 5.4. If the five pieces between two writes of Z are a serial chain: 1 to 2 us a step less (ratio 0.93 to 0.955). If the squares of unit u, then 3 us later, are on another chain of the same length: TensorE waits for the sums of squares, the next piece grows by as much, 0.975 to 1.0.

> Row sums on VectorE, and the block of u-3 behind the affine step. In the run with that order alone the last two pieces were 10.64 and 7.54 us for 7.51 and 10.96, so 0.3 us a step less in sum; the version with the sums on VectorE had won 0.6 us in the last piece, which this order has no use for. Expected: 0 to 0.3 us a step over or under that version, ratio 0.968 to 0.98.

e13: 1.0555 (1.0525 to 1.0586); e14: 1.0050 (1.0016 to 1.0084). Piece 3 shrank by 0.9 us as hoped, but pieces 4 and 5 grew by 4.8. The heads' output now waits behind the block, and with it the output projection and the residual:

```profile
L639 PE MATMUL psum<-heads_out,wo 128*128 128x256 f32 (+2 forms) x384 | 102.4, 396 | 35.1 <-ACT heads_out L848 35.1
```

(0.0 in the changed kernel.) e15: 1.0225 (1.0192 to 1.0259). The block does come 3.2 us behind Z in place of 5.4, and the next piece is 12.9 instead of 7.8. Squares and saved heads stand behind it (22.8 us of waits at the heads' matmuls), and DVE and PE wait for those:

```profile
L626 PE MATMUL psum<-band,V 128*64 128x128 f32 (+2 forms) x1344 | 115.0, 306 | 29.7 <-ACT heads_out L848 22.8 <-ACT band L878 5.6 <-DVE band L1206 0.5
```

Every one of e15's 66 steps has a fall of the clock, 63 of them in piece 2, so how much of its loss is the order and how much the clock is not shown.

e16: 0.9896 (0.9869 to 0.9924), 16 us worse than e6, a miss: e7's order has no squares behind its block, so the one place in which e6 had won was gone. What e13 and e14 say (e14 is 1.4 us a step over e6 at full clock) is this: ACT is the engine on which a second chain, from projections through squares and saved heads, crosses the softmax's, and a block of 2.5 to 3.1 us put ahead of it costs more than it wins. e15 fits this.

## Why the prediction was right and wrong

- **The price of an exponential was right.** Eight in 3.1 us are 0.39 each, for 0.41; 0.31 without the row sum, for 0.31; the row sum 0.08, for 0.10. ACT needs 36.8 us a step, for 37.4, and 79% of the span. Rival 2 needed c over 0.52 and fell.
- **PE was right.** Eight full-weight passes in 0.95 us and up (forecast 1.0), the spread 0.64 (0.65), and 36.8 us a step (36.5), some of it at half clock; at full clock, on core 5, it is 36.5. DVE and POOL are at 75% and 57% of a step (below 80%, 59%). A long copy on DVE took 0.297 us in the mean. Rival 4's waits are there in 8 of these 268 and in 9 of the 116 short ones, some 6 us in all (last section), and not in each as it needed.
- **The start was right in kind, short by a quarter:** the first sum of squares at 22.5 us for 20, -8.1 instead of -10.5. PE waits 3.85 us for the low half of `wv` there. **The layer norm** takes 6.2 us, as forecast.
- **The second run was about right** (-8.2 for -6), and the middle part took in -5.0 of the -8.5 counted for layer norms, fills and drains.
- **Rival 1's condition came true without its time.** The holes behind the keys' DMA closed, 31.6 to 3.3 us, and the 27 us came back at PE as waits for sums of squares and norms (34.2 and 22.0 us, for 10.0 and 16.3 before). A hole at PE was not slack that could be had, since the step did not hang on PE's own work alone.
- **The step that failed** is in the sum: "With ACT as the bound at 37.4 and PE right behind at 36.5, I take 93% of ACT: 40.2 us". The mean step is 41.4. It took the share to which one engine had been filled for a law of the kernel, and the work per engine for the length of the step. The runs show otherwise. ACT's idle time in a step is 4.1 us in one run (e7) and 7.4 in another (e8), and work is worth what its place says. At full clock 2.6 us less of ACT's work in the blocks gave 2.6 (e1), the same with the sum put back on DVE gave 0.8 (e6), 5.0 us of copies between transpose and block cost 4.4 (e5), and 1.1 us of splits outside the turn gave 0.15 (e9). What sets the step is a serial chain that goes through ACT, DVE and POOL in the three turns between blocks (e8), and on ACT ahead of the squares in the fifth piece (e6). The paragraph on new waits had the softmax's part of it in hand, "about level", and the sum priced it at nothing.
- **Why the first run won nothing.** At full clock the three stretches from block to end of transpose grew from 13.0 to 16.5 us, with the blocks in them. The three from there to the next block shrank from 14.3 to 8.6; e5 shows 3.8 us of that coming back with the own copies on ACT. The two pieces at the write of Z grew by 3.0. That is +0.7 us a step, and falls of the granted clock, on which the prediction has no word, make it +1.0. No run has the old softmax in the new orders, so how the +0.7 divides between the block and the orders is not shown.
- **The advantage of the own copies on DVE is real** (e5, 111 us with the falls of the clock) and did not show, because the block holds ACT five times as long as the one exponential did. The net of these and of the new orders is +0.7 us a step at full clock.
- **The cores differ more** (41.0 to 42.3 us a step) by their falls of the clock: 0 us at half clock on core 5, 27.3 on core 1. The repeat of the changed kernel (e0) has the same pair, 41.0 us with none and 42.3 with 27.3, but on core 7. What stays open is what makes the clock fall in one step and not in the next. Nor was it tried to move ACT's past copies out of the turn to POOL.

## What to carry to other kernels

Where four engines hand a unit round in fixed orders, cut the step at fixed events (here the write of the state and the start of each block) and compare the pieces, at the same granted clock; a busy share tells neither the bound nor what a microsecond on an engine is worth. Before replacing several short instructions on different engines by many on one, add up the serial chain from end to end: if that sum is level, expect the step to be level, however much total work has gone. And a long block on an in-order engine can be paid twice, as in e13 and e14: once in its own chain and once by whatever other chain crosses that engine behind it.

## What the runs showed of the hardware

A row sum that rides on an activation is an instruction of its own, reading the accumulator: 0.19 to 0.24 us in the rows, of which 0.08 to 0.09 remain in a row of eight. One reduction over the same 512 columns on DVE takes 0.686 us, so for rows of 64 columns the two cost a unit about the same time (0.65 and 0.69 us), on different engines. The bias, a multiply of 128x8 elements on DVE, takes 0.16 to 0.64 us (median 0.17). Two of them on core 2 of the changed kernel, DVE first and then POOL:

```profile
154.73 0.43 DVE L1156 TENSOR_TENSOR exp_bias<-row_max,inv_norm 128x8 f32<-128x8 f32 x1
...
162.04 0.63 DVE L1156 TENSOR_TENSOR exp_bias<-row_max,inv_norm 128x8 f32<-128x8 f32 x1
```

```profile
154.41 1.42 POOL L1374 TENSOR_TENSOR square_sums<-squares 128x256 f32<-128x256 f32 x2 [2.10 <-ACT squares L884]
...
161.38 1.26 POOL L1405 TENSOR_TENSOR q_rotated<-q_terms 128x512 f32<-128x512 f32 x1
```

Both end with a POOL instruction that was under way: the second at 162.67 beside 162.64, the first at 155.16, where the first of the two additions ends. The bias at 295.46 on core 1, with POOL idle since 294.84, took 0.17. The Trainium skill (SBUF — State Buffer, Who interferes with whom) says that a DVE instruction with two SBUF inputs contends with a GpSimd instruction that reads SBUF, and the trace agrees: the multiply has two such inputs. On average it costs 0.18 us of each long unit (0.349 for 0.17), on DVE; the blocks had their bias in time all the same, as ACT waited 4.4 us in all for it.

The own copies have one input, and on core 1 260 of the 268 long ones took 0.27 to 0.29 us. The other eight took 0.59 to 0.82 (and nine of the 116 short ones 0.47 to 0.50). Each of these had started 0.01 to 0.20 us behind the start of a POOL instruction and ended 0.15 us behind its end. Three copies in a row on DVE with one of them, and the addition beside it on POOL:

```profile
235.96 1.41 DVE L1205 COPY band<-probs_t 32x256 f32<-32x256 f32 x3
```

```profile
236.49 0.72 POOL L1374 TENSOR_TENSOR square_sums<-squares 128x256 f32<-128x256 f32 x1 [1.37 <-ACT squares L884]
```

Four such copies take 1.17 us in the turn shown above. So rival 4's mechanism is there, on the bias often and on the copies seldom: of the 27 long ones that started while POOL was busy, 19 started in the last 0.12 us of its instruction and lost nothing.
